# The next chunk's first gate and up products, placed ahead of a chunk's down products

## The edit

In chunks 0, 1 and 2 the `up` of the next chunk's tile 0 stands ahead of this chunk's `down`. In chunks 1 and 2 `silu` and `hid` of that tile stand there too; in chunk 0 they stay behind it. Where these events stood before, they are taken out. No event is added or dropped.

```diff
+NCHUNKS = 4
...
     def last(c):
-        return [("high", c, HIDS - 1), ("lowh", c, HIDS - 1), ("down", c), ("accout", c)]
+        return [("high", c, HIDS - 1), ("lowh", c, HIDS - 1)] + \
+               ([("up", c + 1, 0), ("silu", c + 1, 0), ("hid", c + 1, 0)] if c < NCHUNKS - 1 else []) + \
+               [("down", c), ("accout", c)]
...
-             ("high", 0, 3), ("lowh", 0, 3), ("best_a", 2), ("best_b", 2), ("down", 0), ("accout", 0), ("up", 1, 0),
+             ("high", 0, 3), ("lowh", 0, 3), ("best_a", 2), ("best_b", 2), ("up", 1, 0), ("down", 0), ("accout", 0),
              ("norm_a", 3), ("norm_b", 3), ("silu", 1, 0), ("hid", 1, 0), ("turned", 3, 0), ("turned", 3, 1),
...
-    tail += hidden(2, 0) + hidden(2, 1) + [("pos", 3), ("gates", 3), ("places_a", 3), ("places_b", 3)] + scats[3]
+    tail += hidden(2, 1) + [("pos", 3), ("gates", 3), ("places_a", 3), ("places_b", 3)] + scats[3]
     tail += hidden(2, 2) + hidden(2, 3) + last(2)
     for ht in range(HIDS):
-        tail += hidden(3, ht) + ([("ws1", ht)] if ht < WPIECES else [])
+        tail += (hidden(3, ht) if ht else []) + ([("ws1", ht)] if ht < WPIECES else [])
```

## The program it belongs to

```python
x = x + xattn(ctx, layernorm(x), ...)         # 16 heads; keys are 1024 latents and 77 context rows
h = layernorm(x).reshape(2048, 256)
shared = silu(h @ sg) * (h @ su) @ sd         # sg, su: 256 x 512, sd: 512 x 256
scores = l2norm(h) @ l2norm(centroids).T      # 8 groups, 32 experts; the best 4 groups, then the best 4 experts
buf[expert, place] = h[token]                 # at most 320 tokens for an expert
routed = gate * (silu(buf @ wg) * (buf @ wu) @ wd), summed by token
out = x + shared + routed
```

## Where the time went without the edit

| | before |
|---|---|
| median of 3 runs | 1649.9 us |
| the profiled execution: its own time, its span | 1647.04 us, 1645.3 us |
| TensorE (PE) busy | 1513.9 us, 92% |
| VectorE (DVE) busy | 1050.6 us, 64% |
| ScalarE (ACT) busy | 796.0 us, 48% |
| GpSimd (POOL) busy | 940.0 us, 57% |
| mean granted TensorE clock, share of full speed | 0.978 |
| the same from 1134 to 1153 us, and from 1170 to 1187 us | 0.64, 0.80 |

### Its profile

How to read it: one execution, slowest core, us unless ns; L and a number is a source line. 1 busy time by engine, 2 the same in 40 slices (tenths; PEclk the granted TensorE clock), 3 DMA queues, 4 the chain that set the end, 5 groups by cost and what they waited for, 6 DMA issues and landing times.

```text
span 1645.3 us, 23810 instructions
## 1 busy us (share of the span) xinstructions
PE 1513.9 (92%) x8086; PEld 1067.2 (65%) x8086; DVE 1050.6 (64%) x1574; ACT 796.0 (48%) x1501; POOL 940.0 (57%) x751
## 2 busy tenths in 40 slices
PE   3899999999999999999999999988899999999995
PEld 2565555555655555565565555546779999999995
DVE  7556666576565665767767776556656566666662
ACT  3355444544444445544454344533336566666662
POOL 4457766666566765766667777784343343334333
PEclk8899999999999999999999999998899999999998
DMA  3032440000000000000011000101246666667664
GB/s 99 16 80 70 101 91 11 24 15 10 18 8 22 15 10 24 15 11 15 10 28 31 27 28 27 44 30 58 81 161 167 175 191 180 172 177 193 171 173 89
DMA packets 99282, 117.93 MB, mean 72 GB/s; under 512 B 10595, under 2 KB 78181, under 8 KB 99173
## 3 DMA queue, kind: packets, MB, share of 16 engines
q1 hardware_dynamic: 82149, 96.97, 20.1%
q0 software_dynamic: 17056, 19.97, 6.2%
HBM read 74.93 MB, written 35.06 MB: 67 GB/s over the span
## 4 chain that ended last, share of the span: by engine, by line
PE 72%; DVE 15%; ACT 6%; POOL 3%; issue 2%; DMA 1%; ACTq 0%; SPq 0%; DVEq 0%; POOLq 0%
PE ps_o L947 13%; PE ps_t L804 8%; PE ps_m L909 8%; PE ps_m L804 8%; PE ps_st L804 7%; PE ps_st L932 6%; DVE arena_r L1307 5%; PE ps_st L936 5%; ACT arena L1590 3%; PE ps_m L841 3%; PE ps_o L841 3%; PE ps_t L967 2%; DVE arena L1318 2%; PE ps_t L1014 2%; PE ps_t L954 2%
## 5 line engine op out<-in xcount | busy, mean ns | idle before, releaser
L744 POOL TENSOR_TENSOR arena<-arena 128x512 f32<-128x512 f32 (+1 forms) x512 | 660.3, 1292 | 345.9 <-ACT arena L1590 307.3
L1590 ACT ACTIVATE arena<-ps_st 128x512 f32<-128x512 f32 (+1 forms) x576 | 327.3, 596 | 463.2 <-PE ps_st L936 430.3
L1307 DVE TENSOR_REDUCE arena_r<-ps_m 128x1 fp32r<-128x1107 f32 x256 | 334.2, 1306 | 179.4 <-PE ps_m L909 175.4
L779 POOL DMA_INDIRECT acc_rows<-arena,ids x96 | 150.8, 1571 | 267.1 <-ACT arena L1653 239.5
L932 PE MATMUL ps_st<-arena_r 128*128 128x512 f32 (+1 forms) x576 | 247.9, 430 | 27.9 <-ACT arena L1590 27.8
L947 PE MATMUL ps_o<-arena 128*64 128x512 f32 (+1 forms) x1152 | 268.5, 601 | 0.0
L936 PE MATMUL ps_st<-arena_r 68*128 68x512 f32 (+2 forms) x576 | 229.7, 399 | 1.9 <-DVE arena_r L1314 1.9
L909 PE MATMUL ps_m<-arena_r 128*128 128x370 f32 x768 | 194.7, 362 | 31.0 <-DVE arena_r L1307 23.1
L909 PEld LDWEIGHTS ps_m<-arena_r 128*128 128x128 f32 x768 | 130.1, 192 | 118.3 <-DVE arena_r L1307 65.6
L932 PEld LDWEIGHTS ps_st<-arena_r 128*128 128x128 f32 (+1 forms) x576 | 106.9, 186 | 106.7 <-ACT arena L1590 84.2
L947 PEld LDWEIGHTS ps_o<-arena 128*64 128x64 f32 (+1 forms) x1152 | 74.2, 137 | 143.2 <-issue 132.0
(11 more groups left out here) (211 smaller groups left out, 1870.9 us busy)
## 6 DMA issues: line engine op xcount, KB each, us to landing
arena<-in_L_ffn_wg_dram SPq DMA_DIRECT2D x32, 512.0 KB, 4.6
arena<-in_L_ffn_wu_dram SPq DMA_DIRECT2D x32, 512.0 KB, 6.4
arena<-in_L_ffn_wd_dram SPq DMA_DIRECT2D x32, 512.0 KB, 3.9
x_slots<-route SPq DMA_DIRECT2D x5, 2176.0 KB, 12.9
arena<-x_slots SPq DMA_DIRECT2D x32, 272.0 KB, 2.7
arena_r<-arena_r SPq DMA_DIRECT2D x30, 275.2 KB, 3.7
arena<-in_L_xattn_Wkv_dram SPq DMA_DIRECT2D x32, 128.0 KB, 2.4
arena<-x_slots SPq DMA_DIRECT2D x32, 68.0 KB, 2.4
```

Of the source, the lines that this page charges most:

```text
L744: pool.tensor_tensor(total, probsT[0:rows, h, 0, :] if kt == 1 else total, probsT[0:rows, h, kt, :], ALU.add).then_inc(added, 1)
L779: pool.indirect_dma_start(out=dst[:, :], in_=y_sb[par][:, c, 0:w], in_offset=None, compute_op=ALU.add, out_offset=bass.IndirectOffsetOnAxi ...
L1307: dve.tensor_reduce(neg[h][:, c:c + 1], ps_m[:, :, 0:PIECE_W], AX.XY, ALU.max, negate=True)\
L1590: act.activation(probsT[0:rows, h, kt, :], ps_st[0:rows, n % 2, :], ACT.Exp).then_inc(exp_done, 1)
```

## On the chip

About level: a run takes 0.31% less time than it did.

The changed kernel takes 1644.48 us (median of nine runs, 1642.34 to 1647.16), the kernel before 1649.93 us (nine runs, 1647.11 to 1652.61). The ratio is 0.9969 with a 95% interval of 0.9958 to 0.9979, which makes 5.1 us less, 3.5 to 6.9 us; the two medians differ by 5.45 us.

The account below looks back on a forecast made before the run. Behind attention TensorE was taken to set the pace. Savings of 4.2, 0.5 and 0.4 us at chunks 1, 0 and 2 make about 5 us, 4.6 us after the seam's loss: 1645.3 us, range 1642.4 to 1648.2 us.

Parts of the forecast that it names:

- What bounds the stretch: Behind attention: TensorE sets the pace, losing time to waits before and inside the down products and slow matmuls behind them.
- Chunk 1, forecast 4.2 us: Chunk 1's down products: 0.74 us wait goes, 3.45 us shrinks to about 1.6, 30 matmuls take 5.2 us; 4.2 us saved.
- Chunk 0, forecast 0.5 us: Chunk 0's down products: moved products fill waits, a new wait of about 2 us opens before group 3's transposes; 0.5 us saved.
- Chunk 2, forecast 0.4 us: Chunk 2's down products: only small waits go, 0.4 us saved.
- The seam to the experts, forecast about 0.4 us lost: Before the first expert: transfers move up by about the same as TensorE; some loss cuts about 5 us to 4.6 us.
- The way to a slower kernel: Group 3's transposes: new wait slows matmuls after it and delays routing, near 1653 us; chance 0.04 for slower by over 0.2%.

## Afterwards

### Why the prediction was right in its sum and wrong in some of its terms

**Main cause.** The kernel became faster because TensorE's long wait inside the down products of chunk 1 is filled with the next chunk's first gate and up products. Before, it waited there 0.74 and 3.45 us, and 30 matmuls behind the wait took 6.65 us. With chunk 2's first products moved ahead of chunk 1's down products, and nothing else moved, the waits sum to 1.84 us, the 30 matmuls take 4.05 us, and the kernel takes 4.5 us less (3.0 to 5.9), where the whole change takes 5.1 us less (3.5 to 6.9). Both halves of this, wait and clock, weigh about the same in that trace: 2.35 and 2.6 us. In the trace of the whole change the waits give 2.3 us there and the 30 matmuls 1.1 us.

**What bounds the stretch: right.** TensorE's waits and the slow matmuls behind them were the loss, and the change removed a part of both.

**Chunk 1, forecast 4.2 us.** The wait was forecast to shrink to 1.6 us and the 30 matmuls behind it to take 5.2 us; the forecast's own end times, 1182.5 against 1186.6 us, give 4.1 us. In the whole change the wait is 1.72 us and the matmuls take 0.98 + 4.59 = 5.57 us; with chunk 1 changed alone, 1.67 and 4.05 us. From one mark behind attention the products that follow start 5.87 us earlier in the whole change. About 2.2 us of this was there ahead of the place (chunk 1's last gate and up products end 49.3 us from the mark, 51.6 us before), so 3.6 us were gained here; with chunk 1 changed alone it was 5.2 us, as all 30 matmuls ran fast. The term was sized well, between the two.

**Chunk 0, forecast 0.5 us: mis-sized.** The products were to fill waits inside the down products and to open a new wait of about 2 us before the transposes of group 3. The new wait came (2.17 us), and at these transposes the lead is 0.6 us, as forecast, but by luck in part: the waits ahead of and inside the down products fell by 0.9 us only (5.70 to 4.80 us), and the 48 down products, which the forecast left as they were, took 2.2 us less (11.06 to 8.91 us), as TensorE's clock stayed high for longer (granted clock 0.79 over the 16 us around them, 0.57 before). The down products end at the same distance from the mark, 34.2 and 34.1 us. The step that failed most was to stop at the new wait. Further on, another wait of 1.40 us, before group 3's scores, disappeared, as VectorE no longer waited 1.56 us for ScalarE to make its first hidden tile. The products that no longer stand behind the down products took 2.8 us, and the waits behind these rose by 2.17 - 1.40 = 0.77 us, so 2.0 us are saved; the trace shows 2.2 us. Changed alone, this chunk made the kernel 2.3 us faster (0.8 to 3.8).

**Chunk 2, forecast 0.4 us: right in the net only.** The lead grew from 5.87 to 6.22 us. But from tile 1 of chunk 2 to tile 1 of chunk 3 TensorE took 18.40 us with the whole change, 18.75 us before and 19.43 us with chunk 1 changed alone. So the products moved here were worth 1.0 us, and 0.7 us of lead was lost ahead of them, mostly in a new wait of 0.52 us for VectorE before group 3's place counts. The forecast had neither.

**The seam to the experts, forecast about 0.4 us lost: mis-sized.** The forecast let the transfers that the first expert awaits move up by about the same as TensorE. Of 6.2 us of lead, 4.5 us arrive at the first expert's products, and 0.7 us more go in the loop behind (421.9 against 421.2 us). The last down product ends 6.25 us earlier, but the first expert's rows can only be read once group 3's scatters have landed. These start 5.9 us earlier and the last one ends only 4.9 us earlier, as they take 0.9 us longer, so TensorE waits 2.07 us for the rows instead of 0.74 us; the matmuls behind are slow. With four scatters fewer that wait is gone and the first expert starts 2.7 us earlier; the kernel then takes 6.9 us less than before (4.8 to 9.1). That these scatters hold up TensorE's first expert is shown by the trace; how much of it reaches the measured time is not resolved, and why the sixteen take 0.9 us longer is not known.

**The errors offset, by luck.** Some 1.7 us too little at chunk 0 met 0.6 us too much at chunk 1 and 2.0 us too much kept at the seam, so a sum of 4.6 us stood close to the measured 5.1 us. From the mark on, the two traces account for 3.9 us of these 5.1 us; that lies within the interval, and with one trace of each kernel the rest is not placed. The runs also show why the parts don't add up: with chunk 1 alone and with the whole change, the transposes of the first expert's rows start 97.76 and 97.74 us from the mark. What chunks 0 and 2 add on TensorE ends in the wait for the rows, and a 4.59 us stretch of slow matmuls in chunk 1 (3.08 us with chunk 1 alone) took 1.5 us of it before that. Alone, the two chunks give 4.5 and 2.3 us, more than the 5.1 us together. Whether chunk 0 still adds anything to the measured time beside chunk 1 stays open, since the intervals overlap.

**The way to a slower kernel** had its mechanism right and its price wrong. The forecast feared that the new wait before the transposes would slow the matmuls after it and delay the routing behind, for a time near 1653 us. The matmuls behind the new wait were slow (six in 2.88 us, 1.64 us before). But in the kernel before, the six behind the wait at the scores had been as slow (2.80 us, now 1.62 us): that slow stretch went together with this wait, so in sum the slow matmuls moved and were not added.

**A theory that fell on the way.** The wait in chunk 1 looked like a wait for one late low part. With that part made earlier and nothing else moved, it became a wait of 3.00 us for VectorE's adds, which stand behind the same routing work: the waits fell from 4.19 to 3.74 us only. Yet the kernel took 3.1 us less (1.6 to 4.5), since 24 matmuls behind that wait took 3.09 us, where 24 of the 30 slow ones of before make 5.3 us (24/30 of 6.65 us). So VectorE's whole block of routing sets the wait, and filling it with independent products is what shortens it.

### What to carry to other kernels

Where one engine waits inside a block for another's long side job, put independent work of the waiting engine ahead of the block; look first whether the waits behind will follow, since a wait that an earlier result removes can give back most of what the new one costs (1.40 of 2.17 us here). Add up the slow matmuls as well as the waits: where the clock falls can be worth as much (2.2 us in chunk 0's down products). Follow the lead to the next joint with a transfer: a part of it is lost where the transfer gained less lead than the engine that awaits it. To see what is late, move it alone: the wait may just pass to the next event in the late engine's list.

### What the runs showed of the hardware

The length of a wait did not decide the clock behind it. Eight matmuls behind a wait of 2.40 us took 1.96 us in one trace, and the same eight behind 2.39 us took 3.65 us in another. Behind 3.00 us, 24 matmuls took 3.09 us; behind 1.72 us, six took 0.98 us and the next 24 took 4.59 us. With only the products of chunk 1 moved, or only the low part made earlier, the clock was 1.00 over the 16 us around chunk 1's down products; in the kernel before it was 0.79. The Trainium skill, "TensorE: Matmul & The Clock Gate", section "What's actually happening", says that a gate lets all or half of the clock's pulses through, by how busy the array has lately been. The traces agree with two levels: in the kernel before, the granted clock is 0.50 from 1178 to 1182 us, inside the slow matmuls, and 1.00 from 1184 to 1186 us, behind them, and a 128x256 matmul takes 0.22 us on average at the one (30 in 6.65 us) and 0.13 us at the other (24 in 3.08 us). They do not tell which part of the recent past decides.

Traces of kernels with the same order around a place agree there. The 48 down products of chunk 0 took 8.84 to 9.02 us in the four traces with products put ahead of them, and 11.06 to 11.18 us in the three without. The 24 last matmuls of chunk 1's down products took 4.59, 4.59 and 4.46 us in the three traces with the products moved at all chunks. Over all timed runs the mean granted clock of the span was 0.977 in the kernel before (29 runs), 0.980 with chunk 1 changed alone (12 runs), and 0.9793 against 0.9775 beside it with the low part early (12 and 17 runs). This speaks for a pattern and against chance, and does not show its rule.
